# Queries of a second head group laid by engines, and key pieces placed closer together

## What was changed

Group 1's queries are laid by ScalarE (eight copies) and VectorE (four subtractions in place of one), as group 0's were. The DMAs carry groups 2 and 3 alone; their number stays twelve. Products of groups 2 and 3 start behind tile 2 instead of 1. The eight last key pieces run behind tiles 8, 9, 10, 11, 12, 14, 16 and 17.

```diff
-N_LAID = 1
-FIRST_QUERY = 1
+N_LAID = 2
+FIRST_QUERY = 2
 READ_AFTER = 2
 QUERY_AT = {FIRST_QUERY + ET * (g - 2) + t: (g, t) for g in range(2, G) for t in range(ET)}
-KEY_TILES = (9, 11, 13, 15, 16, 17, 18, 19)
+KEY_TILES = (8, 9, 10, 11, 12, 14, 16, 17)
 LAST_KEYS = {tile: ET * (N_KEYS - HALF) + i for i, tile in enumerate(KEY_TILES)}
```

## What the kernel has to compute

```python
B, Tt, D = hidden_states.shape          # 4, 512, 512
Ta = audio_kv.shape[1]                  # 1024
scale = HEAD_DIM ** (-0.5)              # HEAD_DIM 32, HEADS 16
a = _layer_norm(audio_kv, ln_gamma, ln_beta)
Q = (hidden_states @ Wq.T).reshape(B, Tt, HEADS, HEAD_DIM).transpose(0, 2, 1, 3)
K = (a @ Wk.T).reshape(B, Ta, HEADS, HEAD_DIM).transpose(0, 2, 1, 3)
V = (a @ Wv.T).reshape(B, Ta, HEADS, HEAD_DIM).transpose(0, 2, 1, 3)
scores = jnp.einsum('bhtd,bhsd->bhts', Q, K) * scale
scores = jnp.where(mask, scores, -inf)
attn = jax.nn.softmax(scores, axis=-1)
out = jnp.einsum('bhts,bhsd->bhtd', attn, V)
out = out.transpose(0, 2, 1, 3).reshape(B, Tt, D) @ Wo.T
return hidden_states + jnp.tanh(gate) * out
```

## Where the time went without the edit

| | us |
|---|---|
| measured runs, median (lowest to highest) | 314.23 (313.61 to 315.02) |
| the profiled execution | 314.09 |
| its span on the slowest core | 312.3 |
| spans of the eight cores | 304.1 to 312.3 |
| PE busy | 275.7 (88%) |
| DVE busy | 194.1 (62%) |
| ACT busy | 91.7 (29%) |
| POOL busy | 118.0 (38%) |
| chain that ended last: PE share | 79% |

### Its profile

The page is one execution under the profiler, slowest core; times in us unless marked ns, Lnnn a source line. Parts: engine busy times, 40 slices in busy tenths (PEclk is TensorE's granted clock), DMA queues, the critical chain, the costliest instruction groups (busy, mean ns, idle before and its releaser), DMA issues.

```text
span 312.3 us, 3800 instructions; the slowest of 8 cores (304.1 to 312.3 us)
## 1 busy us (share of the span) xinstructions
PE 275.7 (88%) x1406; PEld 166.6 (53%) x1406; DVE 194.1 (62%) x355; ACT 91.7 (29%) x148; POOL 118.0 (38%) x77
## 2 busy tenths in 40 slices
PE   0478999959999999999999999998748979999995
PEld 0424548844454345533558568875324646565763
DVE  1476689399349998996342373156706675777334
ACT  2231013624333000103340352131102433556550
POOL 1003543015134675455452000400004863969770
PEclk9978999996999999999999999997978778999999
DMA  7999946338356449240300776830230710000001
GB/s 144 255 343 320 329 153 176 92 91 235 80 165 167 109 109 261 69 134 7 129 0 0 174 165 145 183 82 0 68 86 1 169 35 2 1 2 1 3 3 67
DMA packets 16131, 35.58 MB, mean 114 GB/s; under 512 B 2558, under 2 KB 4895, under 8 KB 15856
## 3 DMA queue, kind: packets, MB, share of 16 engines
q1 hardware_dynamic: 16112, 35.33, 42.2%
HBM read 26.72 MB, written 1.05 MB: 89 GB/s over the span
## 4 chain that ended last, share of the span: by engine, by line
PE 79%; DVE 9%; DMA 4%; ACT 4%; SPq 2%; issue 1%; POOL 0%; ACTq 0%; DVEq 0%
PE bank L1088 12%; PE bank L1288 9%; PE bank L1335 9%; PE bank L1429 6%; PE bank L1451 5%; PE bank L1099 5%; PE bank L1471 4%; PE bank L1209 3%; PE bank L1133 3%; DMA xtok<-in_xtok 2%; PE bank L1269 2%; PE bank L1496 2%; PE bank L1258 2%; PE bank L1250 2%; SPq L495 2%; DVE mx L1026 2%
## 5 line engine op out<-in xcount | busy, mean ns | idle before, releaser
L549 POOL TENSOR_TENSOR rs<-st,r_sb 128x514 f32<-128x514 f32 x32 | 37.9, 1188 | 54.8 <-DVE st L883 47.4
L1026 DVE TENSOR_REDUCE mx<-bank 128x1 f32<-128x512 f32 x64 | 41.9, 686 | 24.6 <-PE bank L1429 23.7
L1429 PE MATMUL bank<-k_rows,q_rows 97*128 97x512 f32 x64 | 32.2, 549 | 9.8 <-DMA q_rows<-q_part 6.1
L767 ACT ACTIVATE pt<-bank 128x1024 f32<-128x1024 f32 x32 | 31.5, 1024 | 30.8 <-PE bank L1451 29.9
L883 DVE TENSOR_TENSOR_SCAN st<-bank,kv 128x256 f32<-128x256 f32 x64 | 40.3, 671 | 0.0
L582 POOL TENSOR_TENSOR acc<-acc,pt 128x1024 f32<-128x1024 f32 x15 | 35.9, 2391 | 3.4 <-ACT pt L767 2.6
L1335 PE MATMUL bank<-c,w_Wk 128*128 128x512 f32 x64 | 32.2, 630 | 0.0
L1288 PE MATMUL bank<-w_Wv,c 128*128 128x512 f32 x64 | 30.5, 606 | 0.4 <-ACT c L661 0.4
L1429 PEld LDWEIGHTS bank<-k_rows,q_rows 97*128 97x128 f32 x64 | 12.6, 213 | 23.5 <-issue 18.2
L873 DVE TENSOR_TENSOR kv<-vb,bank 128x512 f32<-128x512 f32 x32 | 21.7, 680 | 1.7
L1451 PE MATMUL bank<-q_rows,k_rows 98*128 98x256 f32 x128 | 20.8, 308 | 1.8 <-DVE k_part L954 1.3
(11 more groups left out here) (181 smaller groups left out, 451.5 us busy)
## 6 DMA issues: line engine op xcount, KB each, us to landing
vb<-v_rows SPq DMA_DIRECT2D x16, 512.0 KB, 6.8
k_rows<-k_part SPq DMA_DIRECT2D x48, 128.0 KB
w_Wv<-in_Wv SPq DMA_DIRECT2D x2, 1024.0 KB, 16.8
w_Wk<-in_Wk SPq DMA_DIRECT2D x2, 1024.0 KB, 10.1
ctok<-in_ctok SPq DMA_DIRECT2D x2, 1024.0 KB, 17.8
w_Wo<-in_Wo SPq DMA_DIRECT2D x2, 1024.0 KB, 16.2
q_rows<-q_part SPq DMA_DIRECT2D x12, 96.0 KB, 2.2
xtok<-in_xtok SPq DMA_DIRECT2D x2, 512.0 KB, 5.8
```

The lines of the kernel that those rows point to most:

```text
L549: pool.tensor_tensor(rs[:, u % NRS], st[:, u % 2], r_sb[:, u // NPAIR, :].unsqueeze(1).to_broadcast([P, PAIR, OWN]), ALU.mult).then_inc(rs ...
L767: act.activation(pt[step % NPT][:].rearrange("p (e j) q -> p e (j q)", e=2), bank[:, e:e + 2, :], ACT.Exp, scale=SCALE).then_inc(exp_done, 1)
L1026: dve.reduce_max(mx[:, g % 2, i % HALF, n:n + 1], bank[:, tile % 2, :], AX.X).then_inc(scores_read, 1)
L1429: pe.matmul(bank[:, tile % 2, :], q_rows[0:MASK_ROW + 1, g, j, qt * P:(qt + 1) * P], k_rows[g][0:MASK_ROW + 1, j, h * L:(h + 1) * L], star ...
```

## Measured

Faster: a run takes 0.6% less time than it did.

The changed kernel takes 312.85 us (median of 20 runs), the kernel before 314.54 us beside it. By the medians that is 1.7 us. The ratio is 0.994, 95% interval 0.992 to 0.996: some 1.9 us faster, not 4.3. In a few executions one half of the chip ran at a lower clock (358.54 us in one of the changed kernel), and the ratios leave these out.

A forecast was written before the change was run, and what follows sets the result against it. The prediction took TensorE's 6.05 us wait for query transfers before tile 16 as the bound. Its terms, 3.8 + 1.3 - 0.8 = 4.3 us saved, gave 309.9 us, range 307.5 to 313.0.

The forecast's parts named there:

- The wait ahead of tile 16 goes away: Before tile 16, first of group 1: TensorE's 6.05 us wait for query transfers vanishes, since engines lay group 1.
- The new limit is the queue: Before the second pass: group 0's maxima queue behind twelve transfers, land at about 234.9, and TensorE waits 2 us, not 6.
- The transfers start 2.8 us later: At group 3's split: subtractions add 1.1 us, key pieces about 1.7; the second pass still begins 3.8 us earlier.
- the sum: Whole kernel: 3.8 us at the second pass, plus 1.3 at its second step, minus 0.8 for clock, gives 4.3 us.
- The wait at the second step of the second pass goes away: Second pass, second step: earlier splitting of the last key pieces removes a wait of 1.27 us.
- 0.8 us are lost to a lower clock behind the new wait: Behind the new wait for the maxima: a lower clock gives back 0.8 us; the second pass is otherwise unchanged.
- The rival: Tiles 8 to 12: half clock spreads, group 3's split comes 6 us later, time 315 us; no separate chance given.
- the first term: Start of the second pass: maxima there at about 234.9 instead of a start at 238.7, a gain of 3.8 us.

## Looking back

### Why the prediction was right in direction and wrong in size

**The main cause of the outcome.** The kernel takes 1.9 us less (ratio 0.994, 0.992 to 0.996) because TensorE no longer stands still for 6 us ahead of tile 16, the first score tile of group 1. It takes no less than that because the second pass, which computes the scores again with their maxima, needs group 0's row of maxima, and this row stands in the DMA queue behind the twelve query transfers, which now start 4.4 us later. TensorE waits 1.5 us longer ahead of tile 3 and 2.2 us on the mean core just ahead of the second pass, so that the second pass begins 2.3 us earlier and not 6. With the maxima put ahead of the transfers, and nothing else changed, the second pass began 2.7 us earlier still, and the kernel took 305.93 us against 311.79 of the kernel before beside it, a ratio of 0.9815 (0.9755 to 0.9875).

The stages below are counted from the first query product and are means of the eight cores. Both kernels were profiled twice: a first pair, that of the pages, and a second pair on one chip.

**Step by step.**

- *The wait ahead of tile 16 goes away.* Right: tile 16 started 23.3 us after the first query product instead of 25.2. The 6 us for the transfers are gone; 0.7 us for VectorE are left.
- *The new limit is the queue, and TensorE then waits some 2 us for the maxima.* Right: on the slowest core the maxima were ready at 235.4 and were issued at 238.02, when the twelve transfers were out, and the mean core waited 2.2 us.
- *The transfers start 2.8 us later, so the second pass begins 3.8 us earlier.* This is the term that failed. The transfers started 4.4 us later in the first pair and 5.1 in the second, and the second pass began 2.3 and 1.4 us earlier. Between cores with an equally long stretch of low clock the delay is 3.7 us: 2.1 to 2.3 for the new places of the key pieces and query products (measured with group 1 left to the DMA; 1.7 was forecast), and 1.5 for the laying by engines, where 1.1 was forecast, as tile 3 starts 1.5 us later behind VectorE's three more subtractions. The rest is the clock, which the sum had at nothing here. TensorE waits 3.0 us ahead of tile 3 instead of 1.5, and all eight cores then run the next tiles at a granted clock of 0.50. In the kernel before, seven of eight cores did so in the first pair and one in the second; each core that does so is later by some 1.5 us. In the first pair three cores of the changed kernel stayed at 0.50 for twice as long, which is another 1.4 us on each. On the mean core this makes 0.7 us in the first pair and 1.4 in the second. The twelve transfers also took 8.2 us to issue on the mean core instead of 7.7. By luck part of it was made good: from the issue of the maxima to the start of the second pass it took 1.9 us, where the sum had 2.7 (0.7 to issue and an estimate of 2 to land).
- *The wait at the second step of the second pass goes away, 1.3 us, because the last key pieces are split earlier.* The size was right: the second step gained 1.2 us over the first in the first pair, 1.0 in the second. The reason was only one of two: with the key pieces left at their old places and the laying by engines kept, the wait was gone too, as the second pass itself waits for the maxima until after that split.
- *0.8 us are lost to a lower clock behind the new wait, and the second pass otherwise moves as a whole.* The size was right: 0.9 and 0.5 us were given back between the second step and the end. The picture was wrong. The length of the second pass is not fixed: 72.6 us before, 72.2 after the change, and 67.4 when TensorE was given four products to do during the wait (second pair and the kernel beside it). The clock lost in the second pass (full minus granted, added up over time) rose from 4.9 to 6.9 us with the change and fell to 0.9 with the wait filled. The Trainium skill's page "TensorE: Matmul & The Clock Gate", section "HAM oscillation — how this bites in real kernels", describes such a pattern, waits for DMAs followed by matmuls at the lower of the two clocks, with waits of 3 to 5 us in its example. The traces agree on the pattern, with a granted clock of 0.59 in the five microseconds behind the wait and 1.00 when it was filled, but show it behind a wait of 2.6 us on that core.
- *The rival: the low clock spreads over tiles 8 to 12, the split comes 6 us later and nothing is won.* It came true in part: the low clock lay on the tiles behind tile 3, up to tile 8 on three cores, while tiles 9 to 12 ran at the full clock, and the transfers started 4.4 us later, between the 2.8 of the forecast and the 6 of the rival.

Added up, in the first pair: 2.3 + 1.2 - 0.9 = 2.6 us in the profiles, and 1.9 in the 20 runs, where 3.8 + 1.3 - 0.8 = 4.3 was forecast. Of the 1.7 missing in the profiles, 1.5 are the first term. The rest, between the profiles and the runs, is not explained; a single profile's cores differ by 8 us from each other.

**What the parts of the change are worth.** Each half of the change alone won more on the mean core than both together (the query products of groups 2 and 3 start behind tile 2 in all of them). The whole change took 305.4 us against 307.3 of the kernel before. With the laying by engines and the key pieces at their old places it took 303.7 against 307.4, on another chip. With group 1's queries laid by DMA as before, and the key pieces and query products where the change puts them, it took 302.9 against 307.3, or 304.1 if three more executions are counted that took over 310 us; on the other chip it was 303.9 against 307.4. Beside this last kernel, the laying by engines starts the second pass 2.2 us earlier (30.1 against 32.3) and makes it 4.7 us longer (72.2 against 67.5; 68.1 in another execution), because it moves TensorE's wait from ahead of tile 16 to just ahead of the second pass, with the low clock behind it. In the time, that of the slowest core, the two can't be told apart (0.9934 and 0.9898, with intervals that overlap).

**What stays open.** Filling the wait won 2.8 us on the mean core and only 0.003 in the ratio. Half of it is missing on the slowest core, which lay 3.8 us above the mean core with the wait filled and 2.4 without; why the cores then differ more is not known. The 303.7 and 305.93 us kernels were measured on a chip on which the changed kernel did not run, so their distance from it goes through the kernel before. The maxima ahead of the transfers were not tried together with group 1 by DMA. With the maxima ahead, TensorE waited 1.9 to 3.2 us for the next group's row on six of eight cores, behind the key transfers; moving that row too was not tried.

### What to carry to other kernels

When a wait for a transfer is removed, follow the same DMA queue to its next user: a small transfer that stands behind a long train is held until the train is issued (2.6 us here on the slowest core), and moving it ahead of the train (one line) won more here than the change did (ratio 0.9815 against 0.994). A wait of TensorE is priced by what stands behind it as well as by its length: here the kernel with 2.5 us of wait ahead of the dense second pass needed 102.2 us from the first query product to the end, and the one with 7 us of wait ahead of six light tiles 99.8 (101.0 in another execution). The comparison with nothing else changed is that of the filled wait, 98.4. Work added to an engine that is not the bottleneck (VectorE is busy for 62% of the span) can still delay everything if it lands between two tiles that share a bank. And two changes that each win can win less together when both end at the same queue: try each alone.

### What the runs showed of the hardware

- A wait of TensorE of 1.5 us ahead of tile 3 was followed by a granted clock of 0.50 in 7 of 8 cores in the first profile of the kernel before and in 1 of 8 in its second, and in 1 of 8 in each of the two profiles with group 1 left to the DMA. With the wait at 3.0 us, it was so in all 40 cores of the five profiles that have it. The same code can thus be at either clock, and the price of such a wait has to be taken as a spread.
- Splitting a group's subtraction in four pieces costs four times as much, not the same: VectorE's subtraction over 32 partitions took 421 ns and that over 128 partitions 418 ns, both with 256 elements in a row. Lines of the changed kernel's slowest core (groups by form, 205 to 240 us):

```profile
L1019 DVE TENSOR_TENSOR q_rows<-bank,q_part 32x256 fp32r<-32x256 f32 x8 | 3.4, 421 | 2.8 <-ACT q_part L744 2.6
...
L1019 DVE TENSOR_TENSOR q_part<-bank,q_part 128x256 fp32r<-128x256 f32 x2 | 0.8, 418 | 0.0
```
